# Grouped attentions on one Trainium2 core: a turn's values ahead of its tasks on TensorE

## Chip, core and metric

One core of a Trainium2 chip runs one launch. The metric is the device time in microseconds (us). TensorE, VectorE (DVE), ScalarE (ACT), GpSimd (POOL) and SyncE (SP, which only issues DMAs) each run their own queue in order and wait for each other by semaphores.

## What is computed

Four layers on `x` (4 batches of 256 tokens, 256 wide), each a cross-attention to `ctx` (4 x 1601 x 256) and a feed-forward, float32. Only two of the attentions are touched: those of layers 1 and 3, which have 16 query heads in 4 groups that share keys and values, and head width 128. Layer 1 turns queries and keys by position angles and has the 256 tokens of `x` as extra keys; layer 3 has neither.

```python
q = _rms_norm((h @ Wq.T).reshape(B, S, 16, 128), q_norm_w)
k = _rms_norm((kv_in @ Wk.T).reshape(B, L, 4, 128), k_norm_w)
v = (kv_in @ Wv.T).reshape(B, L, 4, 128)
q, k = _rope(q, draft_pos), _rope(k, full_pos)      # layer 1 alone
probs = softmax(einsum('bhqd,bhkd->bhqk', q, repeat(k, 4)) * 128 ** -0.5)
out = einsum('bhqk,bhkd->bqhd', probs, repeat(v, 4)).reshape(B, S, 2048) @ Wo.T
x = x + out
```

## The kernel before

The function `grouped_attention` (L788) builds both attentions: `rope` is true for layer 1, which the document calls the first attention, and false for layer 3, the second. The work is cut into 16 groups (batch x key head). A group has 1024 query rows, done as two units of 512. A unit walks over KT key tiles of 128 rows: 15 in the first attention, 13 in the second, where the last one of the context has 65 rows. One key tile of one unit is a turn, so a group has 30 turns in the first attention and 26 in the second, and they are numbered here from 0 in each group.

Every engine has its own loop over the same turns (TensorE's is at L1192). What TensorE does in turn n:

- `scores(n)` (L1131, matmuls at L1147 to L1149): keys times queries, 3 matmuls of 512 columns into one of 3 PSUM banks. It waits until VectorE has taken the running maximum of turn n - 3.
- the turn's tasks, from the list `GROUP_TURNS`: they prepare the next group and finish the last one. KV (L1045): keys and values of a tile, 6 matmuls. Q (L1060): queries. KX, QX, OX, MX (L1075, L1084, L1092, L1115): transposes of keys, queries, outputs and maxima. NB (L1126): the maximum spread over the partitions. Y (L1104): the output product. All but NB use one of two banks in turn: a task waits until VectorE has freed the bank of the task before the last (`item_free`).
- `values(n - VALUE_LAG)` (L1151, matmuls at L1159): the exponentials of a tile times its value rows, 4 products, 8 matmuls in the trace. VALUE_LAG is KT + 5. It waits for ScalarE's exponential of that tile. The first tile of a unit waits besides for `o_done`: VectorE's outputs() has divided the sums of the unit before, which stand in the same two banks, into o_rows (L1530, L1531). This first tile is not done in its own turn but with the second one, so in each unit one turn has no values (turns 5 and 20 of a group in the first attention, 5 and 18 in the second) and the next has two.

In the other engines a turn is: ScalarE takes the exponential of an old tile (L1292), copies the new scores into a ring (L1277), then the tasks (the weights of task W at L1220, squares at L1236 and L1251, copies of transposes at L1257 and L1264). VectorE: outputs() when a unit has ended, the running maximum (L1505), some of the shifts by the maximum (L1522), then the tasks (k_rows L1474, q_rows L1479, the low part of a split L1445, negmax L1513, the low part of weights L1432). GpSimd does the other shifts (L1396), norms and angles. SP loads the weights of one task W after VectorE has split those of the one before, in the same buffer.

The task lists around the places that matter, by turn. First attention: turn 0 "QX1 MX1", 1 "NB1", 2 "Q0", 4 "Q1", 5 "KX3", 6 "OX0", 7 "KV0 W1", 19 "KX0 KV10", 20 "KV11", 21 "OX1", 22 "Y0". Second: 0 "QX1 MX1", 1 "NB1", 3 "Q0", 5 "Q1", 6 "OX0", 17 "KX0", 18 "KV9", 19 "OX1 KV10", 20 "Y0", 23 "KV12 W2", 24 "KX2", 25 "W0".

Of the kernel before, what the change touches and what calls it, by code (L numbers as in the profile page):

```python
# [787 lines left out]
def grouped_attention(nc, m, name, w, rope):  # L788
# [22 lines left out]
    with Stage(nc, name) as st:  # L811
# [65 lines left out]
        def slot(n):  # L877
            return ring[:, n % RING, :]

        def run(label, turns, attend):  # L880
# [57 lines left out]
            with nc.Block(name=label) as block:  # L938
# [70 lines left out]
                def _(pe):  # L1009
# [121 lines left out]
                    def scores(n):  # L1131

                        u, t = divmod(n, KT)
                        g, G = divmod(u, NG)
                        at, r, _own = tiles[t]
                        if n >= 3:
                            if (n - 3) % KT:
                                pe.wait_ge(peaked, peaks(n - 3))
                            else:
                                pe.wait_ge(kept, n - 2)  # L1140
                        if g and G == 0 and t % 4 == 0:
                            pe.wait_ge(item_free, number[("KX", g - 1, t // 4)] + 1)
                        if g and t == 0:
                            pe.wait_ge(item_free, number[("QX", g - 1, G)] + 1)
                        out = m.ps[0:r, SCORE_BANKS[n % 3], :]
                        cols = slice(G * 512, (G + 1) * 512)
                        pe.matmul(out, kt[0][:, at:at + r], qt[0][:, cols], start=True, stop=False)  # L1147
                        pe.matmul(out, kt[0][:, at:at + r], qt[1][:, cols], start=False, stop=False)  # L1148
                        pe.matmul(out, kt[1][:, at:at + r], qt[0][:, cols], start=False, stop=True).then_inc(st_ready, 1)  # L1149

                    def values(n):  # L1151

                        u, t = divmod(n, KT)
                        r = tiles[t][1]
                        pe.wait_ge(exp_done, n + 1)
                        if t == 0 and u:
                            pe.wait_ge(o_done, u)
                        for i in range(JG):
                            ins = pe.matmul(m.ps[:, 6 + i // 2, (i % 2) * 256:(i % 2) * 256 + VW],  # L1159
                                            slot(n)[0:r, i * P:(i + 1) * P],  # L1160
                                            v_rows[u // NG % 2][0:r, t, :], start=(t == 0 and i % 2 == 0),
                                            stop=(t == KT - 1), skip_group_check=True)
                        ins.then_inc(pv_done, 1)

                    def end_turn(k):

                        if k == 0:
                            pe.wait_ge(item_free, len(items))
                        pe.wait_ge(o_done, UNITS - NG + k + 1)
                        for i in range(JG):  # L1170
                            ins = pe.transpose(m.ps[:, 2 + k, i * P:(i + 1) * P], o_rows[:, k * JG + i, :], m.ident[:, :])
                        ins.then_inc(end_turned, 1)

                    def end_products(k):

                        if k == 0:
                            pe.wait_ge(kept, TURNS)
                            pe.wait_ge(peaked, peaks(TURNS - 1))
                            pe.wait_ge(w_lo, splits[("W", GROUPS - 1, 2)])
                        pe.wait_ge(end_lo, k + 1)  # L1180
                        for q in range(QT):
                            for n, (h, s, v) in enumerate((h, s, v) for h in range(k * REP // NG, (k + 1) * REP // NG)
                                                          for s, v in HALVES):
                                j = h * QT + q
                                ins = pe.matmul(m.ps[:, q, 0:D], ot[s][:, j * P:(j + 1) * P],
                                                wr[2][v][:, h * D:(h + 1) * D], start=(k == 0 and n == 0),
                                                stop=(k == NG - 1 and n == 3 * REP // NG - 1))
                            if k == NG - 1:
                                ins.then_inc(end_ready, 1)

                    does = {"PX": PX, "NX": NX, "KV": KV, "Q": Q, "KX": KX, "QX": QX, "OX": OX, "Y": Y, "MX": MX, "NB": NB}
                    for n, turn in enumerate(turns):  # L1192
                        if attend and n < TURNS:
                            scores(n)
                        for task, g, i in turn:
                            if task in does:
                                does[task](g, i)
                        v = n - VALUE_LAG
                        if attend and 0 <= v < TURNS:
                            if v % KT == 1:  # L1200
                                values(v - 1)
                            if v % KT:
                                values(v)
                        if attend and n == END_AT:
                            end_turn(0)
                        if attend and n == END_AT + 2:
                            end_products(0)
# [2582 lines left out]
```

## Time and profile before

| | |
|---|---|
| median of three runs | 3647.16 us (3644.31 to 3647.42) |
| the profiled execution, its own time | 3644.38 us |
| its span in the trace | 3642.6 us |
| TensorE busy | 3329.1 us, 91% |
| VectorE, ScalarE, GpSimd busy | 64%, 63%, 45% |
| first attention's groups | about 550 to 1685 us of the span |
| second attention's groups | about 2450 to 3515 us |

The span is what the trace covers; some 2 us of the execution lie around it. A busy TensorE is the sum of modelled matmul durations, which overlap, so spacing from start to start tells what a piece of work costs. The line of an instruction is that of the helper which issued it.

### The profile page before, as it was taken

To read this page: it belongs to the slowest core of one execution; us is meant where nothing else is said; L and a number is where in the kernel's file an instruction comes from. 1 tells how busy PE (TensorE), PEld (TensorE's weight loads), DVE (VectorE), ACT (ScalarE), POOL (GpSimd) and SP (SyncE) were. 2 spreads that over 40 slices of the span, in tenths; PEclk is the share of its full clock that TensorE was granted. 3 is DMA by queue.
4 is the path that set the end of the run, shared out by engine and by line. 5 is a ranking of instruction groups with operands and counts; after the bars stand their busy time and mean duration, and the time that the engine had idled before them with its cause. 6 is when DMAs were issued, how large, how long until landed. Compare 5 with 4: busy or idle time off the path is not lost. (4 is left out here: it accounts for less than half of the span.)

```text
span 3642.6 us, 63987 instructions
## 1 busy us (share of the span) xinstructions
PE 3329.1 (91%) x23332; PEld 2875.7 (79%) x23332; DVE 2340.4 (64%) x4546; ACT 2299.4 (63%) x5276; POOL 1645.0 (45%) x1651
## 2 busy tenths in 40 slices
PE   6858958999999999998999999889999999999989
PEld 5658947989989988997666665578888888888888
DVE  7976746676676676665777777436655655555544
ACT  3316736777777777774567666317767677677743
POOL 0012147777777677763121020205545455454534
PEclk7879978999999999999999999899999999999999
DMA  5206521110010010002000000120010100100001
GB/s 187 91 32 224 213 70 38 33 40 24 24 49 16 24 57 16 19 13 73 37 1 37 37 1 1 75 92 27 28 48 21 54 21 21 60 21 16 16 27 38
DMA packets 57175, 175.38 MB, mean 48 GB/s; under 512 B 5860, under 2 KB 27552, under 8 KB 51872
## 3 DMA queue, kind: packets, MB, share of 16 engines
q1 hardware_dynamic: 51008, 131.90, 10.6%
q0 software_dynamic: 3696, 37.68, 2.8%
q8 instruction: 188, 3.08, 0.3%
q10 hardware_dynamic: 2160, 1.71, 0.2%
q14 instruction: 123, 1.01, 0.1%
HBM read 147.14 MB, written 24.13 MB: 47 GB/s over the span
## 5 line engine op out<-in xcount | busy, mean ns | idle before, releaser
L1159 PE MATMUL ps<-a_v_rows,a_ring 128*128 128x129 f32 (+1 forms) x7168 | 943.1, 277 | 7.8 <-ACT a_ring L1292 5.6
L1505 DVE SCALAR_TENSOR_TENSOR a_peak<-ps,a_k_rstd,a_peak 128x512 f32<-128x512 f32 (+1 forms) x768 | 575.1, 749 | 551.5 <-ACT a_ring L1277 542.3
L1396 POOL TENSOR_TENSOR a_ring<-a_ring,a_negb 128x512 f32<-128x512 f32 (+1 forms) x573 | 740.8, 1312 | 360.2 <-ACT a_negb L1286 282.1
L1159 PEld LDWEIGHTS ps<-a_v_rows,a_ring 128*128 128x128 f32 (+1 forms) x7168 | 882.9, 193 | 23.9 <-ACT a_ring L1292 9.5
L1277 ACT ACTIVATE a_ring<-ps,a_k_rstd 128x512 f32<-128x512 f32 (+1 forms) x896 | 616.3, 689 | 450.5 <-PE ps L1149 424.2
L1292 ACT ACTIVATE a_ring<-a_ring 128x512 f32<-128x512 f32 (+1 forms) x896 | 563.8, 632 | 12.1 <-DVE a_ring L1522 6.4
L1147 PE MATMUL ps<-a_qt,a_kt 128*128 128x512 f32 (+1 forms) x896 | 427.1, 477 | 5.0 <-PEq L73 5.0
L1045 PEld LDWEIGHTS ps<-a_wr,a_ct 128*128 128x128 f32 (+1 forms) x2496 | 351.7, 189 | 73.8 <-DVE a_k_rows L1474 22.3
L1045 PE MATMUL ps<-a_wr,a_ct 128*128 128x256 f32 (+1 forms) x2496 | 375.0, 288 | 31.3 <-DMA a_ct<-ctx_lo 16.0
L1149 PE MATMUL ps<-a_qt,a_kt 128*128 128x512 f32 (+1 forms) x896 | 358.0, 400 | 0.0
L1148 PE MATMUL ps<-a_qt,a_kt 128*128 128x512 f32 (+1 forms) x896 | 356.7, 398 | 0.0
L3361 ACT ACTIVATE a_probs<-ps 128x1024 f32<-128x1024 f32 x224 | 229.7, 1026 | 135.7 <-PE ps L3215 134.9
L3553 DVE TENSOR_REDUCE a_parts<-ps 128x1 f32<-128x448 f32 x384 | 222.3, 619 | 57.2 <-PE ps L3177 51.9
L1522 DVE TENSOR_TENSOR a_ring<-a_ring,ps 128x512 f32<-128x512 f32 x323 | 218.4, 678 | 2.9 <-ACT a_negb L1286 2.8
L1149 PEld LDWEIGHTS ps<-a_qt,a_kt 128*128 128x128 f32 (+1 forms) x896 | 167.6, 187 | 43.4
L1147 PEld LDWEIGHTS ps<-a_qt,a_kt 128*128 128x128 f32 (+1 forms) x896 | 170.9, 191 | 7.3 <-issue 5.6
L1148 PEld LDWEIGHTS ps<-a_qt,a_kt 128*128 128x128 f32 (+1 forms) x896 | 170.9, 191 | 1.6
L3215 PE MATMUL ps<-a_qt,a_kt 128*128 128x512 f32 x448 | 164.2, 448 | 2.5 <-ACT a_qt L3348 2.3
L1432 DVE TENSOR_TENSOR a_wr<-a_wf,a_wr 128x1024 fp32r<-128x1024 f32 (+1 forms) x88 | 131.6, 1496 | 52.7 <-ACT a_wr L1220 52.6
L3177 PE MATMUL ps<-a_kt,a_qt 128*128 128x448 f32 (+1 forms) x512 | 154.8, 369 | 4.6 <-ACT a_kt L3329 1.2
L1474 DVE TENSOR_TENSOR a_k_rows<-ps,a_kw 128x128 f32<-128x128 f32 (+1 forms) x448 | 126.3, 283 | 45.7 <-ACT a_v_rows L1240 45.4
L1331 POOL TENSOR_SCALAR a_k_sq<-a_k_sq 128x4 f32<-128x4 f32 (+2 forms) x128 | 26.2, 205 | 285.8 <-ACT a_v_rows L1240 281.1
(468 smaller groups left out, 6201.0 us busy)
## 6 DMA issues: line engine op xcount, KB each, us to landing
a_wf<-in_a_wo SPq DMA_DIRECT2D x32, 512.0 KB, 3.6
a_wf<-in_a_wq SPq DMA_DIRECT2D x28, 512.0 KB, 3.6
a_ct<-ctx_hi SPq DMA_DIRECT2D x8, 1090.0 KB, 5.6
a_ct<-ctx_lo SPq DMA_DIRECT2D x8, 1090.0 KB, 8.3
f_we<-in_f_experts SPq DMA_DIRECT2D x8, 1088.0 KB, 8.4
a_wf<-in_a_wkv SPq DMA_DIRECT2D x28, 256.0 KB, 2.6
ctx_hi<-a_ct SPq DMA_DIRECT2D x4, 1602.0 KB, 5.4
ctx_lo<-a_ct SPq DMA_DIRECT2D x4, 1602.0 KB, 9.3
```

Of the source, the lines that this page charges most:

```text
L1045: ins = pe.matmul(out[0:r, 0:2 * HD], src, wr[0][v][:, c * 2 * HD:(c + 1) * 2 * HD], start=(n == 0), stop=(n == 3 * DC - 1))
L1147: pe.matmul(out, kt[0][:, at:at + r], qt[0][:, cols], start=True, stop=False)
L1148: pe.matmul(out, kt[0][:, at:at + r], qt[1][:, cols], start=False, stop=False)
L1149: pe.matmul(out, kt[1][:, at:at + r], qt[0][:, cols], start=False, stop=True).then_inc(st_ready, 1)
L1159: ins = pe.matmul(m.ps[:, 6 + i // 2, (i % 2) * 256:(i % 2) * 256 + VW], slot(n)[0:r, i * P:(i + 1) * P], v_rows[u // NG % 2][0:r, t, :], ...
L1277: act.activation(slot(n)[0:r, :], m.ps[0:r, SCORE_BANKS[n % 3], :], ACT.Copy, scale=k_rstd[0:r, g % 2, t:t + 1]).then_inc(kept, 1)
L1292: act.activation(slot(n)[0:r, :], slot(n)[0:r, :], ACT.Exp).then_inc(exp_done, 1)
L1396: pool.tensor_tensor(slot(n)[0:r, :], slot(n)[0:r, :], negb[0:r, u % 2, :], ALU.add)\
L1505: dve.scalar_tensor_tensor(out=peak[0:r, :], in0=m.ps[0:r, SCORE_BANKS[n % 3], :], scalar=k_rstd[0:r, u // NG % 2, t:t + 1], in1=(slot(n - ...
L1522: dve.tensor_tensor(slot(n)[0:r, :], slot(n)[0:r, :], m.ps[0:r, MAX_BANK, :], ALU.add)\
L3361: act.activation(flat2(probs[n % 3][:, :, :]), flat2(m.ps[:, first:first + 2, :]), ACT.Exp)\
L3553: dve.tensor_reduce(to, slot(("R", h, j))[:, 0:n], AX.X, ALU.max, negate=True).then_inc(neg_done, 1)
```

## The change

In TensorE's loop the values of a turn move from behind the turn's tasks to ahead of them. Nothing else is edited; the lists, the waits and the other engines' programs stay.

```diff
@@ -1192,15 +1192,15 @@
                     for n, turn in enumerate(turns):
                         if attend and n < TURNS:
                             scores(n)
-                        for task, g, i in turn:
-                            if task in does:
-                                does[task](g, i)
                         v = n - VALUE_LAG
                         if attend and 0 <= v < TURNS:
                             if v % KT == 1:
                                 values(v - 1)
                             if v % KT:
                                 values(v)
+                        for task, g, i in turn:
+                            if task in does:
+                                does[task](g, i)
                         if attend and n == END_AT:
                             end_turn(0)
```

## Rows read from the trace of the kernel before

**Rows 1.** Windows: stretch, busy us (instructions) per engine, TensorE's clock, DMA share, GB/s.
```profile
600.00:1650.00 1050.00, 1027.26 (x7394) 935.27 (x7394) 710.48 (x1202) 790.82 (x1958) 764.39 (x771) 1.00 0.09 28
2500.00:3450.00 950.00, 902.31 (x6408) 824.93 (x6409) 558.52 (x945) 677.55 (x1726) 498.73 (x479) 0.98 0.10 31
```

**Rows 2.** TensorE's waits, first attention, 600 to 1650: total us, times, longest.
```profile
PE ps L1092 <- DVE a_o_rows L1531: 8.2, 14, 1.5
...
PE ps L1159 <- ACT a_ring L1292: 3.5, 3, 1.2
...
PE ps L1126 <- DVE a_negmax L1513: 2.1, 12, 0.2
PE ps L1104 <- DVE a_ot L1445: 1.6, 3, 0.5
```

**Rows 3.** TensorE's waits, second attention, 2500 to 3450.
```profile
PE ps L1126 <- DVE a_negmax L1513: 20.4, 11, 2.0
PE ps L1115 <- DVE a_zt L1445: 16.0, 3, 6.1
PE ps L1045 <- DVE a_k_rows L1474: 7.7, 14, 0.6
```

**Rows 4.** Timeline, first attention, group 5, turns 4 to 6: start, duration, instruction, idle before.
```profile
915.14 1.05 PE L1159 MATMUL ps<-a_v_rows,a_ring 128*128 128x129 f32 x8
915.34 0.28 ACT L1251 ACTIVATE a_square<-ps 128x128 f32<-128x128 f32 x1 [0.67 <-PE ps L1060]
...
916.51 0.69 DVE L1479 TENSOR_TENSOR a_q_rows<-ps,a_qw 128x512 f32<-128x512 f32 x1 [1.06 <-ACT a_square L1251]
...
917.33 0.69 DVE L1531 TENSOR_TENSOR a_o_rows<-ps,a_rsum 128x512 f32<-128x512 f32 x1
917.46 0.40 PE L1149 MATMUL ps<-a_qt,a_kt 128*128 128x512 f32 x1
...
918.16 0.63 PE L1092 MATMUL ps<-ident,a_o_rows 128*128 128x128 f32 x4 [0.31 <-DVE a_o_rows L1531]
...
918.63 1.95 PE L1159 MATMUL ps<-a_v_rows,a_ring 128*128 128x129 f32 x16
```

**Rows 5.** Timeline, second attention, group 5, turns 17 to 19.
```profile
2822.93 0.60 PE L1075 MATMUL ps<-ident,a_k_rows 128*128 128x128 f32 x4
...
2823.72 0.59 ACT L1257 ACTIVATE a_kt<-ps 128x512 fp32r<-128x512 f32 x1
...
2824.52 0.68 DVE L1445 TENSOR_TENSOR a_kt<-ps,a_kt 128x512 fp32r<-128x512 f32 x1
...
2824.96 0.87 PE L1045 MATMUL ps<-a_wr,a_ct 128*128 128x256 f32 x6
...
2825.33 0.69 DVE L1531 TENSOR_TENSOR a_o_rows<-ps,a_rsum 128x512 f32<-128x512 f32 x1
...
2825.66 0.40 PE L1147 MATMUL ps<-a_qt,a_kt 128*128 128x512 f32 x1
...
2826.36 0.60 PE L1092 MATMUL ps<-ident,a_o_rows 128*128 128x128 f32 x4
...
2827.53 0.97 PE L1045 MATMUL ps<-a_wr,a_ct 128*128 128x256 f32 x6 [0.57 <-DVE a_k_rows L1474]
```

**Rows 6.** Timeline, second attention, two group boundaries.
```profile
2719.72 0.66 PE L1126 MATMUL ps<-ident_r,a_negmax 128*128 128x128 f32 x4 [1.71 <-DVE a_negmax L1513]
...
2775.04 0.86 PE L1045 MATMUL ps<-a_wr,a_ct 128*65 128x256 f32 x6
...
2775.94 0.27 ACT L1236 ACTIVATE a_square<-ps 65x128 f32<-65x128 f32 x1
...
2782.36 0.63 ACT L1220 ACTIVATE a_wr<-a_wf 128x512 fp32r<-128x512 f32 x1 [2.12 <-DMA a_wf<-in_a_wkv]
...
2785.95 0.66 PE L1126 MATMUL ps<-ident_r,a_negmax 128*128 128x128 f32 x4 [1.96 <-DVE a_negmax L1513]
```

**Rows 7.** Windows behind a boundary: stretch, TensorE busy, clock, DMA share, GB/s.
```profile
2720.10:2724.10 4.00, 4.00 (x20) 0.57 0.10 40
```

## The prediction

> **What bounds the kernel now.** I read the busy time by windows first, to find the two grouped attentions and their limit; then TensorE's own waits in each of them; then the timeline around each wait that recurs once per group. In the first attention (with rotary angles) TensorE is busy 1027.3 of 1050 us, in the second 902.3 of 950 [rows 1]. So in both TensorE sets the pace, and a reordering on TensorE can only change its stalls. The waits name them. In the first: OX on o_rows, 8.2 us in 14 waits, one per group; NB on negmax, 2.1 in 12; values on the exponential, 3.5 in 3; Y on the split of OX, 1.6 in 3 [rows 2]. In the second: NB on negmax, 20.4 in 11; MX on the last split, 16.0 in 3; KV on k_rows, 7.7 in 14 [rows 3]. These idle times start at the modelled end of the last matmul; I size a stall by starts instead, which gives a little more.
>
> **What the change moves.** A turn on TensorE was scores S, tasks T, values V; it becomes S, V, T. Nothing is added or removed, no other engine's order changes, and no DMA is issued by TensorE. The bare order costs nothing if the seams are free, and the rows say they are: a KV of six matmuls takes 0.70 us from its start to the next S (2824.96 to 2825.66), where no V lies between, and that S takes 0.70 to the next task (2825.66 to 2826.36), the same as elsewhere [rows 5]. A V takes 0.90, the difference between a pair (1.95) and a single one (1.05) [rows 4].
>
> **A rule for the stalls.** Written as a stream, T V S T V S becomes T S V T S V. From a task of turn a to a task of turn b TensorE does the same work as before when both turns hold equally many V. A turn holds one, but the code gives none to turns 5 and 20 of a group in the first attention (5 and 18 in the second) and two to the turn after. So a wait that hangs on an earlier task through ScalarE, VectorE or a DMA keeps its length, and only three kinds of wait change: one where such an uneven turn lies at an end, one where V itself waits (it comes sooner after the task that is its cause), and one whose cause is an S.
>
> **Part 1, first attention, turn 6: +0.90 per group.** OX0 waits for o_rows of VectorE's outputs(). Its chain, in group 5: the products of Q1 end where V starts, 915.14; ScalarE had been waiting for them (its idle time ended by L1060) and starts the squares at 915.34; VectorE's q_rows start 916.51, behind them in VectorE's order o_rows at 917.33 for 0.69; OX0 starts 918.16, 3.02 us behind the end of Q1. It could have started 0.23 behind the last score matmul at 917.46, so it stalls 0.47 [rows 4]. After the change the first V of turn 6 stands in OX0's place and waits for the same o_rows, since it overwrites the sums they are made from. Between Q1 and it TensorE has no V any more: the one of turn 4 is ahead of Q1, and turn 5 has none. So the cover shrinks by 0.90 and the stall grows to 1.37. That is 14 groups x 0.90 = +12.6 us. Bounds: 0 if the chain hung on scores and not on Q1 (the ScalarE row says Q1), 12.6 otherwise. I take 12.6. What is behind the waiting V: OX0, S of turn 7 and everything after; nothing hides it, as TensorE is the pace.
>
> **Part 2, first attention, turn 20: +0.18 per group.** KV11 needs the bank of KX0 of turn 19 freed by the split on VectorE. Between the two stood KV10, V and S; the V goes, as turn 20 has none. A KX result is copied by ScalarE in 0.59 and split by VectorE in 0.68 [rows 5]; with 0.20 from the start of the next block to ScalarE's start (915.14 to 915.34 [rows 4]) and some 0.05 at each hand-over, that is 1.57 against a cover of 0.70 + 0.70 = 1.40. So 14 x about 0.18 = +2.5; bounds 0 and 14 x 0.4 = 5.6 if VectorE comes to it late.
>
> **Part 3, second attention, turn 19: -0.34 per group.** KV10 waits there for the k_rows of KV9: OX1 starts 2826.36 [rows 5] and takes 0.47 at most, as OX0 does (918.16 to 918.63 [rows 4]), so KV10 could start at 2826.83 and starts at 2827.53: 0.70 lost, in 14 groups [rows 3, 5]. Now two V (1.8 us) come between and this wait is gone: -0.70. But the first of these V waits for o_rows, and o_rows stands on VectorE behind the split of KX0 (turn 17), from which the V of that turn no longer separates it. From the end of KX0 (its start is in [rows 5]): 0.20 to ScalarE as in part 2, copy 0.59, hand-over 0.03, split 0.68, then o_rows as now ends 1.50 after the split started (2824.52 to 2826.02), so 0.82 + 1.50 = 2.32, and 0.11 to 0.14 to the start of the waiting matmul (917.33 + 0.69 to 918.16 in [rows 4]): 2.46. Cover: S, KV9, S = 0.70 + 0.70 + 0.70 = 2.10. A new stall of 0.36 or 0.37. Net -0.34 x 14 = -4.8 us; bounds -9.8 (no new stall) and 0 (as long as the old one).
>
> **Part 4, the group boundary of the second attention: 0.** The largest waits hang on a task: KV12 starts 2775.04, ScalarE takes its result at once (2775.94) and then the weights of W2; VectorE splits these, SP then loads the next ones, ScalarE waits 2.12 us for that DMA, and from there splits and the maximum lead to NB at 2785.95 [rows 6]. Both ends are tasks of turns with one V, so the 20.4 us stay, and by the same rule the 16.0 us of MX [rows 3]. V of turn 1 will now wait for its exponential before NB, inside the same time. Bounds: -14 x 0.90 = -12.6 if the chain hung on scores; 0. I take 0, because ScalarE's row starts at the end of KV12.
>
> **Small terms.** NB in the first attention: ScalarE's copy of a score comes sooner relative to the task, so up to the whole 2.1 us can go; I take -2.1. Y on OX1's split in three groups: the VectorE work that delays it is now older by then; -1.6 taken, bounds 0 and -1.6. Values on the exponential, three groups: V comes sooner by a V and a KV, 1.6 us, but the stall of part 1 and shorter KV waits behind it give that back; 0 taken, bounds 0 and +4.8.
>
> **Sum.** 12.6 + 2.5 - 4.8 - 2.1 - 1.6 = +6.6 us. On the profiled execution's 3644.38 us that is 3651.0; on the median of the three runs, 2.8 us higher, 3653.8. I give 3651.
>
> **A rule against it.** Behind NB of another boundary, before which TensorE sat idle for 1.71 us [rows 6], the granted clock is 0.57 of full speed over 4 us [rows 7]; four of the eleven ordinary boundaries look like that, and the mean of the first attention is 1.00 [rows 1]. Work at the 1.2 GHz level takes twice as long, so 0.43 x 4 = 1.7 us are lost at each. The Trainium skill (TensorE: Matmul & The Clock Gate, "Why this matters for your kernels") wants no long idle gaps between bursts of matmuls, or the clock falls. The gap becomes two with a V between them, so by that rule the clock may stop falling there. It is priced below as a rival from the row alone.
>
> **Rivals.**
> Slower: the new V stall of part 3 eats the whole gain. Place: VectorE in turns 17 and 18; price 14 x (0.70 - 0.36) = 4.8 us, so 3656, and with part 2 at its upper bound 3659. It decides when o_rows comes more than about 0.1 us later than I worked out, since from +7.3 us a run is slower. For it: VectorE is strictly in order, and POOL work runs beside it. Against it: each duration is from a row.
> Faster: the boundary chain of part 4 hangs on scores, not on KV12. Then up to 0.90 goes at each boundary, -12.6, total 3638. For it: 20.4 us is the largest wait. Against it: the start of ScalarE at the end of KV12.
> Clock: the falls at the boundaries stop. With four of them, -6.9 us, so 3644, still no measurable change; with more falls, at eight boundaries, 3658.
> It doesn't do what it says (tasks' waits merely move into V): then only the seams change, 3647, also no change.
>
> **How the numbers follow.** A measurement here tells about 0.2%, 7.3 us, from no change: 3639.9 to 3654.5. The forecast (3651) has 0.45, clock or a plain move (3644 to 3647) 0.15, slower rival 0.22, faster rival 0.18. Of the forecast and the middle cases nearly all lies within 0.2%, a little of the forecast above it: same 0.54, slower 0.27, faster 0.19. The range for 8 in 10 goes from the faster rival, 3638, to the slower one with the late split and the clock, 3662.
>
> **What would show it.** Right: TensorE's waits of the first attention show V (L1159 in this kernel's numbers) on o_rows some 14 times at about 1.2 us idle each, and OX none; KV on k_rows is gone in the second, V on o_rows appears there 14 times at about 0.2 to 0.3 idle; NB on negmax stays with 11 waits of about 1.5, the rest of that time as V on the exponential. Wrong: if NB and V together at the boundary lose much less than 20 us, the chain was not held by KV12; if V on o_rows stays at the old 8 us, it was not held by Q1; if matmul spacing inside a turn changes, the seams were not free.

## The result, and the profile after

| | before | after |
|---|---|---|
| median | 3644.22 us (18 runs, 3638.35 to 3650.21) | 3653.56 us (18 runs, 3648.22 to 3659.73) |
| ratio, 95% interval | | 1.0023 (1.0017 to 1.0029) |
| the profiled execution, its own time | 3644.38 us | 3657.26 us |
| its span in the trace | 3642.6 us | 3655.5 us |
| TensorE busy | 3329.1 us, 91% | 3337.4 us, 91% |

The change makes the kernel slower by 0.23%, 6 to 11 us by the interval. That is just past the edge between "within 0.2%", which the forecast held likeliest, and "slower by over 0.2%". The time forecast, 3651 us, is 2.6 us under the median. The profiled execution of after is 3.7 us above its median, so of the 12.9 us between the two spans about nine are the usual difference.

The two attentions moved in opposite directions. An ordinary group (from the first score matmul of its turn 0 to that of the next group) can be read from the start times of four rows. Before, groups 5 of the first and of the second attention (start, duration, instruction):

```profile
903.44 0.48 PE L1147 MATMUL ps<-a_qt,a_kt 128*128 128x512 f32 x1
...
973.43 0.47 PE L1147 MATMUL ps<-a_qt,a_kt 128*128 128x512 f32 x1
...
2780.16 0.47 PE L1147 MATMUL ps<-a_qt,a_kt 128*128 128x512 f32 x1
...
2844.70 0.48 PE L1147 MATMUL ps<-a_qt,a_kt 128*128 128x512 f32 x1
```

After:

```profile
907.98 0.48 PE L1147 MATMUL ps<-a_qt,a_kt 128*128 128x512 f32 x1
...
979.10 0.48 PE L1147 MATMUL ps<-a_qt,a_kt 128*128 128x512 f32 x1
...
2799.03 0.48 PE L1147 MATMUL ps<-a_qt,a_kt 128*128 128x512 f32 x1
...
2863.14 0.48 PE L1147 MATMUL ps<-a_qt,a_kt 128*128 128x512 f32 x1
```

The first attention's group went from 69.99 to 71.12 us, the second's from 64.54 to 64.11. Over groups 1 to 14 the first attention lost 23.0 us and the second won 10.2, which together is nearly all of the 12.9 between the spans.

TensorE's waits of after, first attention, 600 to 1650 (total us, times, longest), which answer to [rows 2]:

```profile
PE ps L1159 <- DVE a_o_rows L1531: 20.6, 14, 2.4
PE ps L1159 <- ACT a_ring L1292: 8.4, 3, 2.8
PE ps L1075 <- POOLq L1360: 3.9, 3, 1.3
```

The 8.2 us of OX (L1092) on o_rows are gone, and the values (L1159) wait 20.6 us for the same o_rows, again 14 times. The three waits on the exponential have more than doubled, from 3.5 us. NB (L1126) and Y (L1104) have left the list.

The second attention, 2500 to 3460, which answers to [rows 3]:

```profile
PE ps L1115 <- DVE a_zt L1445: 16.4, 3, 6.0
PE ps L1126 <- DVE a_negmax L1513: 13.9, 12, 1.2
PE ps L1159 <- ACT a_ring L1292: 4.2, 10, 0.6
PE ps L1159 <- DVE a_o_rows L1531: 2.8, 14, 0.2
...
PE ps L1045 <- DVE a_k_rows L1474: 1.0, 1, 1.0
```

KV (L1045) on k_rows, 7.7 us in 14 waits before, has one wait left (in group 0). The values have two new ones: o_rows, 14 times 0.2, and the exponential of turn 1, which takes over what NB has lost.

The wait of part 1 in the timeline, first attention, group 5, turns 4 to 6 (as [rows 4]):

```profile
918.10 1.05 PE L1159 MATMUL ps<-a_v_rows,a_ring 128*128 128x129 f32 x8
...
918.90 1.64 PE L1060 MATMUL ps<-a_wr,a_zt 128*128 128x512 f32 x6
...
920.39 0.39 PE L1147 MATMUL ps<-a_qt,a_kt 128*128 128x512 f32 x1
...
920.58 0.28 ACT L1251 ACTIVATE a_square<-ps 128x128 f32<-128x128 f32 x1 [1.23 <-PE ps L1060]
...
921.76 0.69 DVE L1479 TENSOR_TENSOR a_q_rows<-ps,a_qw 128x512 f32<-128x512 f32 x1 [1.46 <-ACT a_square L1251]
...
922.57 0.69 DVE L1531 TENSOR_TENSOR a_o_rows<-ps,a_rsum 128x512 f32<-128x512 f32 x1
...
923.41 2.02 PE L1159 MATMUL ps<-a_v_rows,a_ring 128*128 128x129 f32 x16 [1.19 <-DVE a_o_rows L1531]
```

From the end of Q1 (920.39, where the next scores start) to the waiting matmul it is 3.02 us, the same as before. But the values of turn 4 (918.10) are now ahead of Q1, so TensorE has 0.90 less to do in that time.

### The profile page after: what moved, and what is told of

It is laid out like the page before. It is cut to its first block and busy times, and to the rows that moved or that the text cites. A ratio compares the mean times of both kernels' runs of the same rounds, so it can differ in the third digit from the quotient of the medians.

```text
span 3655.5 us, 63987 instructions
## 1 busy us (share of the span) xinstructions
PE 3337.4 (91%) x23332; PEld 2894.4 (79%) x23332; DVE 2348.1 (64%) x4546; ACT 2266.5 (62%) x5276; POOL 1645.7 (45%) x1651
## 5 line engine op out<-in xcount | busy, mean ns | idle before, releaser
L1159 PEld LDWEIGHTS ps<-a_v_rows,a_ring 128*128 128x128 f32 (+1 forms) x7168 | 927.5, 192 | 132.2 <-ACT a_ring L1292 33.6
L1159 PE MATMUL ps<-a_v_rows,a_ring 128*128 128x129 f32 (+1 forms) x7168 | 942.6, 277 | 41.5 <-DVE a_o_rows L1531 26.3
L1277 ACT ACTIVATE a_ring<-ps,a_k_rstd 128x512 f32<-128x512 f32 (+1 forms) x896 | 617.0, 689 | 127.8 <-PE ps L1149 121.8
L1045 PE MATMUL ps<-a_wr,a_ct 128*128 128x256 f32 (+1 forms) x2496 | 400.7, 298 | 21.4 <-DMA a_ct<-ctx_lo 15.5
L1147 PE MATMUL ps<-a_qt,a_kt 128*128 128x512 f32 (+1 forms) x896 | 387.8, 433 | 5.0 <-PEq L73 5.0
L1045 PEld LDWEIGHTS ps<-a_wr,a_ct 128*128 128x128 f32 (+1 forms) x2496 | 331.5, 190 | 33.1 <-DVE a_wr L1432 10.7
L1148 PE MATMUL ps<-a_qt,a_kt 128*128 128x512 f32 (+1 forms) x896 | 357.6, 399 | 0.0
L1149 PE MATMUL ps<-a_qt,a_kt 128*128 128x512 f32 (+1 forms) x896 | 356.9, 398 | 0.0
L1236 ACT ACTIVATE a_square<-ps 128x128 f32<-128x128 f32 (+1 forms) x448 | 124.7, 278 | 221.2 <-PE ps L1045 214.9
```

The lines of the kernel that those rows point to most:

```text
L1045: ins = pe.matmul(out[0:r, 0:2 * HD], src, wr[0][v][:, c * 2 * HD:(c + 1) * 2 * HD], start=(n == 0), stop=(n == 3 * DC - 1))
L1277: act.activation(slot(n)[0:r, :], m.ps[0:r, SCORE_BANKS[n % 3], :], ACT.Copy, scale=k_rstd[0:r, g % 2, t:t + 1]).then_inc(kept, 1)
```

## Experiments

Every kernel below differs from the one before or after by a choice, turn by turn, of whether the values go ahead of the tasks or behind them, and by tasks moved in the lists. TensorE's loop was written as

```diff
-                        for task, g, i in turn:
-                            if task in does:
-                                does[task](g, i)
                         v = n - VALUE_LAG
-                        if attend and 0 <= v < TURNS:
-                            if v % KT == 1:
-                                values(v - 1)
-                            if v % KT:
-                                values(v)
+                        ahead = n % T in AHEAD[rope]
+                        mine = [k for k in (v - 1, v) if 0 <= v < TURNS and v % KT and (k == v or v % KT == 1)]
+                        for first in (True, False):
+                            for k in mine if attend and ahead == first else ():
+                                values(k)
+                            for task, g, i in turn if first else ():
+                                if task in does:
+                                    does[task](g, i)
```

and each diff gives the turns of a group in which the values go ahead: `True` is the first attention, `False` the second. Line numbers stay. The results, each against runs of the kernel before on the same chip:

| | median us | before | ratio, 95% interval |
|---|---|---|---|
| second attention alone | 3629.95 | 3643.25 | 0.9962 (0.9948 to 0.9976) |
| all but turn 4 of the first | 3638.51 | 3643.25 | 0.9990 (0.9981 to 0.9999) |
| turns 0, 1 of the second | 3625.24 | 3643.25 | 0.9954 (0.9941 to 0.9967) |
| turns 19, 20 of the second | 3632.16 | 3643.25 | 0.9971 (0.9961 to 0.9981) |
| turns 0, 1, 19, 20 of the second | 3610.22 | 3642.04 | 0.9916 (0.9903 to 0.9929) |
| turns 0, 1, 19, 20 of the second, Q1 in turn 3 | 3610.90 | 3642.04 | 0.9916 (0.9903 to 0.9929) |
| the same with Q1 in turn 3, and turns 0, 1 of the first | 3605.00 | 3642.04 | 0.9902 (0.9888 to 0.9917) |
| full change, Q1 in turn 3 | 3651.25 | 3642.04 | 1.0037 (1.0023 to 1.0051) |
| full change, W0 later | 3611.84 | 3642.74 | 0.9915 (0.9900 to 0.9930) |
| full change, Q1 in turn 6 | 3655.26 | 3642.74 | 1.0036 (1.0024 to 1.0048) |
| turns 0, 1 of both and 19, 20 of the second, Q1 in turn 6, W0 later | 3592.08 | 3642.74 | 0.9860 (0.9845 to 0.9875) |
| the same turns, Q1 in turn 3, W0 later | 3568.24 | 3643.07 | 0.9795 (0.9782 to 0.9808) |

Stalls in the text below are sized by starts, as in the prediction: start of the waiting matmul, less the start of the last matmul ahead of it, less what that spacing is without a wait.

**1. Does each attention have its own sum?**

```diff
-GROUPS = B * KVH
+GROUPS, AHEAD = B * KVH, {True: (), False: range(26)}
```

> The new order in the second attention alone; the first keeps the old one. Theory: each attention has its own sum. The ordinary group of the second takes 64.11 us instead of 64.53 (the net of turn 19, -0.40), and the four ordinary boundaries with a clock fall (66.0 to 66.2 us before) come down to 64.11 too, since the gap there is cut in two: fourteen groups give about -10, group 0 another -1, so some 3633 us beside 3644. Rival: the missing clock falls were an accident of the one profiled execution and come back: then only -6, 3638, and four groups of 65.7. The first attention stays at 69.96 per ordinary group in both.

Measured: 13.3 us less than before. The ordinary group of the second attention takes 64.15 to 64.25 us, groups 1 to 14 together 10.1 less than before, group 0 two less; the first attention's ordinary groups stay at 69.95 to 69.99. One of the eleven ordinary groups still shows a clock fall (66.3 us). So the sums are apart, and the change taken in the second attention alone is a gain: all of its loss comes from the first.

**2. Does part 1 hang on Q1 losing the values behind it?**

```diff
+GROUPS, AHEAD = B * KVH, {True: [t for t in range(30) if t != 4], False: range(26)}
```

> The new order everywhere but in turn 4 of the first attention, where the values stay behind Q1. Theory (the stall of turn 6 hangs on Q1, and what changed is that no values lie behind Q1 any more): one V of 0.90 is between them again, so the wait of the values of turn 6 on o_rows falls from 1.43 us to about 0.5 per group, the ordinary group from 71.13 to 70.2, and with 14 of them 13 us go, some more if the clock falls behind the longest of these waits go too: 3637 to 3641 beside 3653.6 for the full change. Rival: the values of turn 6 wait because they stand ahead of OX0 and read nothing of Q1; o_rows comes from VectorE when it comes: then the wait stays at 1.4 and the time at 3653.

Measured: 3638.51, 15 us under the full change's median. TensorE's longest wait, first attention, 600 to 1650:

```profile
PE ps L1159 <- DVE a_o_rows L1531: 9.7, 14, 2.0
```

The wait on o_rows is halved, from 20.6 to 9.7 us, by one V behind Q1 that does not touch turn 6. By starts the ordinary stall fell from 1.43 to 0.50, the group from 71.13 to 70.24. The theory holds; that the values merely stand first in turn 6 is not the cause.

**3. The rule, tried where neither order has it: the boundary.**

```diff
+GROUPS, AHEAD = B * KVH, {True: (), False: (0, 1)}
```

> The old order everywhere but in turns 0 and 1 of the second attention, where the values go ahead of QX1, MX1 and NB. Theory (only the number of V between cause and wait counts; the boundary chain starts at KV12 of turn 23): KV12 is still followed by its own V, and NB now has the V of turn 1 ahead of it, so there is one more V between them than in either order alone. MX and NB and the V of turn 1 together lose 0.9 less per group: 1.7 instead of 2.6 us, and the gap is in two pieces, so the clock does not fall: ordinary groups of 63.6 us all fourteen, -12.6 - 6 = -19, some 3625 us beside 3644. Rival A (the chain hangs on the scores or on the exponential of turn 1): the stall only moves from NB to the values of turn 1, groups of 64.5, and only the clock falls go: 3638. Rival B (the clock falls stay): 3631.

Measured: 18.0 us less than before, ordinary groups of 63.60 to 63.77 us (group 1 has 63.31), and 64.25 to 64.33 in groups 2, 6 and 10 (64.9 to 65.1 before). The timeline at the boundary between groups 4 and 5:

```profile
2776.62 0.63 ACT L1220 ACTIVATE a_wr<-a_wf 128x512 fp32r<-128x512 f32 x1 [2.11 <-DMA a_wf<-in_a_wkv]
...
2777.16 0.62 ACT L1292 ACTIVATE a_ring<-a_ring 128x512 f32<-128x512 f32 x1
...
2777.83 1.16 PE L1159 MATMUL ps<-a_v_rows,a_ring 128*128 128x129 f32 x8
...
2780.21 0.66 PE L1126 MATMUL ps<-ident_r,a_negmax 128*128 128x128 f32 x4 [1.23 <-DVE a_negmax L1513]
```

ScalarE still waits 2.11 us for the weights' DMA, as in [rows 6], so the chain is as long as it was. But one more V lies inside it: MX does not wait any more (0.42 before), the values of turn 1 wait 0.14 to 0.44 and NB 1.43, against some 2.6 for the three before and in the full change. The rule named the gain, 0.9 per group, ahead of the run. Neither pure order can have it, because in both the V's behind KV12 and ahead of NB are equally many.

**4. Part 3 without its price.**

```diff
+GROUPS, AHEAD = B * KVH, {True: (), False: (19, 20)}
```

> The old order everywhere but in turns 19 and 20 of the second attention. Theory (the new wait of the values of turn 19 came from the V missing behind KX0 of turn 17): KX0 keeps its V behind it, so o_rows is there when the values of turn 19 start, and KV10 still has two V more behind KV9: both stalls go, -0.83 per group, ordinary groups of 63.7 us where the clock holds, 3632 to 3633 us beside 3644; the clock falls at the boundaries stay. Rival: o_rows is late for another reason than KX0's split (VectorE's own order): the values of turn 19 still wait 0.44, groups of 64.1, 3638.

Measured: 11.1 us less than before, ordinary groups of 63.6 to 63.8 where the clock holds. TensorE's waits, second attention, 2500 to 3440, all of them:

```profile
PE ps L1126 <- DVE a_negmax L1513: 20.8, 11, 2.1
PE ps L1115 <- DVE a_zt L1445: 16.9, 3, 5.9
PE ps L1115 <- DVE a_peak L1505: 2.5, 11, 0.2
```

KV on k_rows is gone and no value waits for o_rows: with the V of turn 17 behind KX0, its split comes early enough. So the new stall of the full change was the missing V, as worked out, and not VectorE's own lateness.

**5. Both gains in one kernel.**

```diff
+GROUPS, AHEAD = B * KVH, {True: (), False: (0, 1, 19, 20)}
```

> The old order but in turns 0, 1, 19 and 20 of the second attention: the two earlier partial kernels in one. Theory (the two gains hang on different chains, KV9 to KV10 and KV12 to NB, and each counts its own V): they add up, -11 and -18: 3614 us beside 3643, ordinary groups of the second attention at 62.85. Rival (KV12 comes sooner once KV10's wait is gone, and the boundary then waits longer for the DMA of the weights, which does not come sooner): one of the two is given back in part, 3621 to 3625.

Measured: 3610.22, 31.8 us less, ordinary groups of 62.8 to 62.9. The gains add up: nothing is given back at the boundary.

**6 and 7. Q1 a turn sooner, and the first attention's boundary.**

```diff
-        "QX1< MX1", "NB1 KR6<", "Q0 KR7<", "RA3", "Q1 RA4 PR0 GP4", "KX3< RA5 GP5", "OX0 QN0 RA6 GA4 GP6",
+        "QX1< MX1", "NB1 KR6<", "Q0 KR7<", "Q1 RA3", "RA4 PR0 GP4", "KX3< RA5 GP5", "OX0 QN0 RA6 GA4 GP6",
+GROUPS, AHEAD = B * KVH, {True: (), False: (0, 1, 19, 20)}
```

> As the kernel with turns 0, 1, 19 and 20 of the second attention ahead, and besides Q1 of the first attention stands in turn 3 of the lists of all engines instead of turn 4. Theory (OX0 of turn 6 waits for o_rows because VectorE does the q_rows of Q1 first): S and V lie once more between Q1 and OX0, 1.6 us, more than the 0.5 us of the ordinary groups and nearly the 1.7 of groups 3, 7 and 11: the wait of OX0 goes, 11 us less than the same kernel with Q1 in turn 4, 3603. Rival (o_rows hang on the last values of the unit or on VectorE's own load): OX0 keeps 0.5, 3614.

and with the same list

```diff
+GROUPS, AHEAD = B * KVH, {True: (0, 1), False: (0, 1, 19, 20)}
```

> As the kernel with Q1 in turn 3, and besides the values of turns 0 and 1 of the first attention ahead of QX1, MX1 and NB. Theory (same rule as at the boundary of the second attention): NB of turn 1, 0.385 us in twelve groups, gets 0.9 more cover and does not wait any more: -4.6, some 3599 us. Rival: the values of turn 1 now wait for their exponential, or Q0 of turn 2 for its bank, as much as NB did: 3603.

Measured: 3610.90, no gain from Q1, a miss. In the ordinary groups OX0's stall does fall, from 0.50 to 0.15, though not by the time of S and V; in groups 3, 7 and 11, where VectorE has the angle tasks RA3 and RA4 in these turns, it grows from 1.7 to 2.8 or 2.9, and the sum over the groups stays (10.9 and 10.6). The boundary then gives 3605.0: NB's stall goes from 0.385 to 0.19, half of what was expected. In the profiled executions this makes the ordinary group 0.18 shorter, some 2 us in all; the rest of the 5.9 us between the medians of 6 and 7 is not traced to the boundary.

**8. Q1 a turn sooner in the full change.** The list is that of 6.

```diff
+GROUPS, AHEAD = B * KVH, {True: range(30), False: range(26)}
```

> The full change with Q1 of the first attention in turn 3 instead of turn 4 for all engines. Theory (the added wait of the values of turn 6 is Q1's chain through ScalarE and VectorE, about 3.0 us from the end of Q1, with 1.6 of scores and KX3 beside it): with S and V of turn 4 there too the cover is 3.2 and the wait of 1.43 goes in the ordinary groups, about 1.1 of 2.7 is left in groups 3, 7 and 11: 20 to 24 us less than the full change, 3630 to 3633 beside 3653.6. Rival (the values of turn 6 wait because they stand at the front of their turn, whatever Q1 does): 3653.

Measured: 3651.25. The stall of the values of turn 6 falls from 1.43 to 1.00 only, and in groups 3, 7 and 11 it grows from 2.6 to 2.8 up to 3.7 to 4.1. The theory as I had stated it, a chain of 3.0 us from Q1, falls; so does the rival that Q1 doesn't matter. What VectorE does there, and the waiting values, group 5:

```profile
919.51 0.69 DVE L1479 TENSOR_TENSOR a_q_rows<-ps,a_qw 128x512 f32<-128x512 f32 x1 [0.54 <-ACT a_square L1251]
920.61 0.75 DVE L1505 SCALAR_TENSOR_TENSOR a_peak<-ps,a_k_rstd,a_peak 128x512 f32<-128x512 f32 x1 [0.41 <-ACT a_ring L1277]
...
921.48 0.69 DVE L1531 TENSOR_TENSOR a_o_rows<-ps,a_rsum 128x512 f32<-128x512 f32 x1
...
922.32 2.02 PE L1159 MATMUL ps<-a_v_rows,a_ring 128*128 128x129 f32 x16 [0.76 <-DVE a_o_rows L1531]
```

The q_rows of Q1 (919.51) are sooner in the group, but o_rows (921.48) are no longer the next thing behind them: the maximum of turn 4 (920.61) comes in between, and it waits for ScalarE's copy (L1277), which itself stands behind the squares of Q1. A turn sooner, Q1 has a longer queue between itself and o_rows.

**9. What the boundary hangs on.**

```diff
-        "QX1< MX1", "NB1", "KX3<", "Q0", "", "Q1", "OX0", "KV0 QN0 W1", "KV1", "KV2 QN1", "KV3", "KV4 N0", "KV5 KN0",
+        "QX1< MX1", "NB1", "KX3<", "Q0", "W0<", "Q1", "OX0", "KV0 QN0 W1", "KV1", "KV2 QN1", "KV3", "KV4 N0", "KV5 KN0",
-        "KX2", "W0 KN3 NX0",
+        "KX2", "KN3 NX0",
+GROUPS, AHEAD = B * KVH, {True: range(30), False: range(26)}
```

> The full change, and the task W0 of the second attention (ScalarE's copy of the next weights, which waits for their DMA) moved from turn 25 to turn 4 of the next group for all engines. Theory (the boundary waits hang on KV12, W2, the DMA, W0, and no order of TensorE's values changes that): with no W0 in front of the exponentials and maxima the waits of the values of turn 1 (0.7), of NB (1.43) and of MX (0.44) go in the eleven ordinary groups, 27 us together: ordinary groups of 61.5 us, 3626 beside 3653.6. Rival (they hang on scores and the maximum, which stand in the same turns): groups stay at 64.1, 3653.

Measured: 3611.84, against 3653.56 of the full change, 14 us under the 3626 that I expected. TensorE's waits, second attention, 2510 to 3440:

```profile
PE ps L1159 <- DVE a_o_rows L1531: 6.5, 29, 0.3
PE ps L1115 <- DVE a_peak L1505: 2.7, 11, 0.2
...
PE ps L1115 <- DVE a_zt L1445: 1.0, 3, 0.3
PE ps L1126 <- DVE a_negmax L1513: 0.4, 1, 0.4
```

NB fell from 13.9 to 0.4 us, the values of turn 1 from 4.2 to nothing, and with them the three long waits of MX in groups 3, 7 and 11, from 16.4 to 1.0, which I had not counted. Groups 3, 7 and 11 fell from some 70 us to 62.5, and the granted clock of this stretch is 1.00 where the full change has 0.99. ScalarE's wait for the weights is gone as well; in the full change, over the same stretch, it was

```profile
ACT a_wr L1220 <- DMA a_wf<-in_a_wkv: 39.9, 14, 5.9
```

and in this kernel no such row is left. That the boundary hangs on W0 is shown. The run takes W0's wait for its DMA and W0's own work on ScalarE and VectorE away together, so how much belongs to the wait alone is not shown; that the chain begins at KV12 rests on experiment 3 alone. The move has its price: W0 in turn 4 makes o_rows of turn 6 late, a new stall of 0.49 per group (the 29 waits of the first row are those of turns 6 and 19), so that the ordinary group is 62.45 and not 61.5. MX's wait on the maximum (0.2 idle, 0.44 by starts) stayed too; it hung on something else.

**10. Q1 behind OX0.**

```diff
-        "QX1< MX1", "NB1 KR6<", "Q0 KR7<", "RA3", "Q1 RA4 PR0 GP4", "KX3< RA5 GP5", "OX0 QN0 RA6 GA4 GP6",
+        "QX1< MX1", "NB1 KR6<", "Q0 KR7<", "RA3", "RA4 PR0 GP4", "KX3< RA5 GP5", "OX0 Q1 QN0 RA6 GA4 GP6",
+GROUPS, AHEAD = B * KVH, {True: range(30), False: range(26)}
```

> The full change, with Q1 of the first attention behind OX0 in turn 6 instead of in turn 4, for all engines. With Q1 a turn sooner (turn 3) the wait of the values of turn 6 only fell from 1.43 to 1.00: ScalarE squares Q1 and VectorE makes its q_rows ahead of the copy, maximum and shift of turn 4, and o_rows stand behind all of these. Theory: Q1's work on ScalarE and VectorE is what makes o_rows late wherever it stands ahead of them; behind OX0 it can't. Then o_rows follow the values of turn 4 by about 1.2 us against 1.6 of scores and KX3, the wait goes, 24 us less: 3627 to 3630 beside 3653.6. Rival A (VectorE's maximum and shifts make o_rows late without Q1): 0.5 to 1.0 left, 3639 to 3645. Rival B (Q1 in turn 6 makes KV0 of turn 7 or OX0's followers wait as long): 3653.

Measured: 3655.26. The stall of the values of turn 6 is 0.67 with no Q1 ahead of it at all: the wait of rival A, though not its time (3639 to 3645). For KX0 of turn 19 now waits 0.4 to 0.5 for GpSimd in most ordinary groups, so that the ordinary group is only 0.3 shorter (70.83), and KV4 of turn 11 waits 1.45 for k_rows in groups 3, 7 and 11. VectorE and the waiting values, group 5:

```profile
917.71 0.69 DVE L1479 TENSOR_TENSOR a_q_rows<-ps,a_qw 128x512 f32<-128x512 f32 x1 [1.73 <-ACT a_square L1251]
918.81 0.75 DVE L1505 SCALAR_TENSOR_TENSOR a_peak<-ps,a_k_rstd,a_peak 128x512 f32<-128x512 f32 x1 [0.41 <-ACT a_ring L1277]
919.48 0.68 DVE L1522 TENSOR_TENSOR a_ring<-a_ring,ps 128x512 f32<-128x512 f32 x1
920.07 0.74 DVE L1505 SCALAR_TENSOR_TENSOR a_peak<-ps,a_k_rstd,a_peak 128x512 f32<-128x512 f32 x1
920.73 0.17 DVE L1530 RECIPROCAL a_rsum<-ps 128x4 f32<-128x4 f32 x1
920.94 0.69 DVE L1531 TENSOR_TENSOR a_o_rows<-ps,a_rsum 128x512 f32<-128x512 f32 x1
...
921.78 2.02 PE L1159 MATMUL ps<-a_v_rows,a_ring 128*128 128x129 f32 x16 [0.43 <-DVE a_o_rows L1531]
```

Here it is Q0 of turn 2: VectorE sits idle 1.73 us for its squares, and from 918.81 works without a break through two maxima and a shift to o_rows. As these rows read, ScalarE's squares hold up both engines' queues, whichever query product they belong to, and o_rows stand at the end of VectorE's; no run took the squares away.

**11 and 12. All together.**

```diff
+GROUPS, AHEAD = B * KVH, {True: (0, 1), False: (0, 1, 19, 20)}
```

with W0 in turn 4 as in 9, and Q1 behind OX0 as in 10 or in turn 3 as in 6.

> Old order but in turns 0 and 1 (both attentions) and 19 and 20 (second), Q1 of the first attention behind OX0 in turn 6, W0 of the second in turn 4 of the next group. Theory: all the causes found are apart from each other, so the gains add up: 3605 with Q1 in turn 3, less OX0's wait that was left (10.8 us in all), less NB and values at the second attention's boundary (17.6): about 3577. Rival (with these gone, the next wait on the same chain is nearly as long, as at turn 3 for Q1): 3590 to 3600.

Measured: 3592.08, the rival. TensorE's longest wait in the first attention (600 to 1650) is new:

```profile
PE ps L1060 <- DVE a_kt L1445: 13.4, 14, 1.0
```

Q1 in turn 6 needs the bank of KX3, whose split stands on VectorE behind o_rows: 1.26 us per group.

> Old order but in turns 0 and 1 (both attentions) and 19 and 20 (second), W0 of the second attention in turn 4 of the next group, and Q1 of the first in turn 3 instead of behind OX0 in turn 6, where it had to wait 1.26 us for the bank of KX3. Theory (the two attentions are priced separately, each by its own waits): the second as with Q1 in turn 6 (ordinary group 61.35), the first as with Q1 in turn 3 (69.4 instead of 70.69): 17 us less than 3592, some 3575. Rival (the first attention's loss in that kernel is not Q1's wait): 3590.

Measured: 3568.24, 7 us under the theory and 2.05% under before (1.92 to 2.18%), the lowest time of the study. Where it stands, in windows of the two attentions (TensorE, its weight loads, VectorE, ScalarE and GpSimd busy, clock, DMA share, GB/s):

```profile
600.00:1650.00 1050.00, 1031.36 (x7422) 943.97 (x7421) 705.59 (x1209) 794.27 (x1964) 769.28 (x773) 1.00 0.09 28
2480.00:3400.00 920.00, 919.05 (x6649) 847.52 (x6648) 578.63 (x980) 705.52 (x1779) 521.63 (x498) 1.00 0.10 32
```

In the second attention TensorE is busy 919.05 of 920 us where it was 902.3 of 950 [rows 1]; all groups take 61.3 to 61.8. Neither order of the whole loop comes near that.

## Why the prediction was right, and where not

The terms, as predicted and as the traces of before and after have them (stalls by starts, groups 1 to 14):

| step | predicted us | measured us |
|---|---|---|
| part 1, turn 6, first | +12.6 | +13.2 |
| part 2, KV11 of turn 20, first | +2.5 | +3.8 |
| part 3, turn 19, second | -4.8 | -5.3 |
| part 4, the boundary, second | 0 | +0.5 |
| NB, first | -2.1 | -2.1 |
| Y, first | -1.6 | -0.1 |
| values on the exponential, three groups, less KV behind them | 0 | +2.2 |
| waits of single groups of the first, not in the prediction | - | -1.2 |
| sum | +6.6 | +11.0 |

**The rule for the stalls held.** The large waits between tasks kept their length where the turns had equally many V; where they had not, they changed by a V (0.90) or, where there had been slack, by what was left of it. It gave the opposite signs of the two attentions, and it foretold experiments 2, 3, 4 and 5 within a few us. One reading under it was wrong without harm: the scores do not take 0.70 everywhere. Behind values or transposes they take 0.78, as their second matmul comes 0.08 later there. After the change it is the KV behind the values that takes 0.08 more (0.79 for 0.71), so that scores, KV and values together take 2.29 to 2.30 in either order, and the seams are free in the sum.

**Part 1 was right in size and incomplete in cause.** The stall went from 0.50 to 1.43 per group, +0.93 against +0.90. Q1 is the cause where it stands (experiment 2), but the prediction's picture of one chain from Q1 to o_rows is too simple: the rows of experiments 8 and 10 read as a queue on ScalarE and VectorE behind the squares of a query product, which gets longer when Q1 is sooner and is left, shorter, when Q1 is away. For moving values past Q1 the picture was enough; for moving Q1 it failed, and runs 6, 8, 10 and 11 missed by it.

**Part 2** was undersized: 0.27 per group for 0.18, inside its bounds. No run of its own undid it, so the chain through KX0's bank is argued and not shown.

**Part 3** came out in both its halves. KV10's wait by starts was 0.82 and is gone; the values wait 0.44. In the timeline (second attention, group 5, turns 17 to 19; to hold against [rows 5]):

```profile
2842.63 0.60 PE L1075 MATMUL ps<-ident,a_k_rows 128*128 128x128 f32 x4
2842.99 0.48 PE L1147 MATMUL ps<-a_qt,a_kt 128*128 128x512 f32 x1
...
2843.91 0.69 DVE L1445 TENSOR_TENSOR a_kt<-ps,a_kt 128x512 fp32r<-128x512 f32 x1 [0.24 <-ACT a_kt L1257]
...
2844.72 0.69 DVE L1531 TENSOR_TENSOR a_o_rows<-ps,a_rsum 128x512 f32<-128x512 f32 x1
...
2845.56 2.02 PE L1159 MATMUL ps<-a_v_rows,a_ring 128*128 128x129 f32 x16 [0.20 <-DVE a_o_rows L1531]
```

From the end of KX0 (where the scores start, 2842.99) to the waiting matmul it is 2.57 us, where I had worked out 2.46; the 0.1 is ahead of the split. The slower rival, for which o_rows had to come later still, did not arise, and experiment 4 shows that the term could be avoided.

**Part 4** was right: MX, NB and the values of turn 1 stall 46.2 us for 45.7 before, and 9 shows that the chain runs through W0. The faster rival is out.

**The small terms failed.** Y's three waits of 0.76 became 0.15 in every group: turn 21, with OX1, holds two V and turn 22, with Y0, one, so by my own rule a V less lies between them. I did not apply it there and took -1.6 for what is -0.1. The values on the exponential grew by 5.0 in groups 3, 7 and 11 and the KV around them gave back 2.8; I had counted on the whole of it. With part 2 (1.3) these two (1.5 and 2.2) make 5.0 us; smaller differences the other way leave the sum 4.4 short. NB's -2.1 agrees partly by luck: I took the whole of its idle time, 2.1, but by starts it stalled 0.385 in each of twelve groups, 4.6 in all, and about half of that is left.

**The clock rival came true and was paid back.** Before, four ordinary groups of the second attention (4, 8, 9 and 12) took 66.1 instead of 64.5 us, and [rows 7] has the clock in one of them; after, none does. In this execution the clock is full behind NB's wait, now that it is cut in two; behind two of the three long waits that part 1 made in the first attention (2.4 us each, groups 3 and 7) it has fallen. Two windows of after, 4 us behind the boundary of group 4 in the second attention and 6 us in group 3 of the first:

```profile
2741.60:2745.60 4.00, 4.00 (x29) 3.69 (x30) 1.63 (x4) 3.12 (x6) 2.71 (x3) 1.00 0.16 61
776.50:782.50 6.00, 6.00 (x36) 5.82 (x37) 5.00 (x7) 1.70 (x3) 6.00 (x5) 0.72 0.01 3
```

The Trainium skill (TensorE: Matmul & The Clock Gate, "Why this matters for your kernels") warns against long idle gaps between bursts of matmuls. Both windows agree with its direction, but the waits behind which the clock fell here, 1.7 to 2.4 us, are shorter than the gaps that it warns of. The gain is about 6.2 us (four times 1.55). The loss: groups 3, 7 and 11 of the first attention grew by 13.1 together, of which the stalls explain some 6, so about 7 are the clock. I had priced the falls at the boundary alone and not asked what the longer waits of part 1 would do; that the two cancel is luck. Stalls and clock together make 11.8 of the 12.8 us by which the groups 1 to 14 grew between the two profiled executions; the remaining 1.0 is open. The medians differ by 9.3, so an ordinary execution loses less than the profiled one.

## What to carry to other kernels

When an engine that sets the pace has two kinds of work in a turn, write its order as a stream and count, for each wait, what lies between its cause and itself: a swap of the two kinds changes only the waits across an uneven turn, those of the piece that was moved, and those that hang on work which stays in place (here the scores). The same count shows where to swap in some turns only, behind a cause in the one order and ahead of its wait in the other; that brought far more than either order throughout. A step that another engine makes late is a queue and not a chain of fixed length, so before moving its cause look at what else that engine does in between.

## What the runs showed of the hardware that was not expected

Behind a wait of TensorE in one piece the granted clock fell more often than behind about the same time in two pieces. With NB's wait whole (about 2 us) four of eleven ordinary boundaries show a fall, before and again in experiment 4:

```profile
2580.61 0.66 PE L1126 MATMUL ps<-ident_r,a_negmax 128*128 128x128 f32 x4 [1.95 <-DVE a_negmax L1513]
```

```profile
2581.00:2585.00 4.00, 4.00 (x21) 3.62 (x21) 0.66 (x2) 2.28 (x5) 3.02 (x3) 0.60 0.07 25
```

With the same time cut into 0.4 to 0.9 and 1.43 by the values of turn 1, the full change has none, experiments 1 and 10 one each, experiments 2 and 8 two each; with 0.1 to 0.4 and 1.43 (experiments 3, 5, 6 and 7) there is none. 0.60 over 4 us is 1.6 us lost, so the wait of 1.95 us above cost TensorE nearly twice its length. These runs do not tell the number of pieces from the length of the longest one: before, the waits of 1.5 us in one piece in groups 3, 7 and 11 of the first attention show no fall. What decides between a boundary with a fall and one without was not settled.
